# Where the attention output is transposed, and new step orders, in a four-layer attention kernel on 8 cores

## The chip, the cores and the metric

The kernel runs on the 8 cores of one Trainium2 chip. Every core runs the same program on its own eighth of the data and none waits for another, so the time is that of the slowest core. It is device time in microseconds (us), the median of several executions; smaller is better. On each core TensorE (PE, matmuls and transposes into the PSUM memory), VectorE (DVE), ScalarE (ACT) and GpSimd (POOL) each run their own list of instructions in order and wait for one another through semaphores only. SP issues the DMAs.

## What is computed

The input is x, 128 sequences of 64 rows of width 128, with a context of the same shape. It goes through four layer groups, each with attention of 16 heads of width 8; all of it is in float32:

```python
# L0: x += attn(ln(x), causal) @ Wo; x += attn(ln(x), context) @ Wo; x += gelu(ln(x) @ W1) @ W2
# L1: x += rope_attn(rmsnorm(x), context) @ Wo
# L2: x = ln(x + attn(x, causal) @ Wo); x = ln(x + attn(x, context) @ Wo); x = ln(x + gelu(x @ W1) @ W2)
# L3: x += attn(ln(x)) @ Wo; x += attn(ln(x), context) @ Wo; x += gelu(ln(x) @ W1) @ W2
scores = jnp.einsum('bhqd,bhkd->bhqk', q, k) * scale
p = jax.nn.softmax(scores, axis=-1)
o = jnp.einsum('bhqk,bhkd->bqhd', p, v)
```

## The kernel before

A core holds 8 streams of 128 rows (two sequences each) and takes each through 7 attention layers. One stream in one layer is a unit n, so there are 56 units (n = layer times 8 plus stream). The work of a unit is cut into steps that run in different phases j of a software pipeline: j = -3 to 59. In phase j the engines work on the statistics and root of the norm ahead of unit j+3 (pre norm), its QKV product for j+2 (`qkv`), the spread of K over slots for j+1 (`expand`), scores and softmax of j (`scores`, `maximum`, `shift`, `transposes`, `exps`, each in two halves where it says so), the probabilities times V for j-1 (`values`), the output projection and the residual of j-2 (`project`, `residual`), the MLP's first product and gelu of j-3 (`mlp_up`, `gelus`), and its second product of j-4 (`mlp_down`). Only the layers 1, 4 and 6 have an MLP. So the phases 11 to 18, 35 to 42 and 51 to 58 are "MLP phases", in which `mlp_up` runs; here they are called the first, second and third MLP stretch. Phases 3 to 10, 19, 22 and 24 also make the K and V of the context (`make_ctx`).

Each engine's list is this loop over j, with one order of steps for MLP phases and one for the others, both written out by hand. Nothing is reordered at run time. The norm's variance is taken on DVE, its inverse root on POOL (`inverse_root`, L426 and L429), and the row is normed on DVE (L1034, L1035, `pre_norm_end`) or for the MLP of two layers on POOL (L437, `mlp_norm_end`). POOL also adds the biases to x (`attention_bias`, `mlp_bias`, L462 and L465) and expands K (L505).

PE writes four kinds of PSUM bands: the scores; the transposed scores; `ps_back` for `values`, projection and MLP output; and the two that the change touches. `ps_hidden` (512 columns) takes the MLP's first product (L766), the context's products (L840), and in its first 128 columns the transposed attention output of unit j-2 (`turn_attention`, L872), which ACT copies to `attn_t` (L603) for `project` (L745). `ps_wide` takes QKV (L816 to L824), and before it the transposed input of QKV (H) and of the MLP, in its first 256 columns (`turns`, L894), which ACT copies to `turned` (L591, L593, L595). Since `turn_attention` writes in the band of the first product and of the context, it waits for the gelu of j-4 and for the last copy of the context product of the phase before (`ctx_copied`, by L635 for V and L640 for K). ACT's functions gelu and exp need different tables, so each MLP phase has two table loads.

## Time and profile before

| | us |
|---|---|
| median of 3 runs (349.01 to 350.55) | 349.87 |
| the profiled execution, its own time | 349.13 |
| span of its slowest core, core 5 | 347.3 |
| spans of all 8 cores | 341.5 to 347.3 |
| PE busy on core 5 | 300.9 |
| DVE busy | 254.5 |
| ACT busy | 227.4 |
| POOL busy | 187.3 |

The table is of one execution, on its slowest core. Busy time of PE is modelled and overlaps where matmuls are pipelined, so it is read beside what the engine waited for. A phase is seen in the trace by its scores matmuls (L730), the first of which starts each phase; "phase length" below is the time from one such start to the next. A timeline row gives start, duration, engine, line, operation, output, inputs and, in brackets, how long the engine had been idle and what ended that. Rows with "x" and a count hold several instructions in a row.

### The profile page before, as it was taken

The page shows a single profiled execution, that of the slowest core. Times are in us where ns is not written, and L with a number is a line of the kernel's source. Part 1 is how long each engine was busy: PE and PEld are TensorE (multiplying, and loading weights), DVE is VectorE, ACT ScalarE, POOL GpSimd, SP SyncE. Part 2 cuts the span into 40 slices and gives each one's busy share as a digit, 9 for nine tenths or more (in the row PEclk, how much of TensorE's full clock was granted, in tenths as well). Part 3 has the DMA queues.
Part 4 walks back from the last instruction along what each step waited for, and adds up shares of the span by engine and source line. Part 5 has one row for each costly group of instructions (what it writes and reads, how often), then busy time and mean ns, then how long its engine had stood idle before and what let it go on. Part 6 is the DMA issues. An engine that isn't in the chain of part 4 may idle for free.

```text
span 347.3 us, 16653 instructions; the slowest of 8 cores (341.5 to 347.3 us)
## 1 busy us (share of the span) xinstructions
PE 300.9 (87%) x7104; PEld 223.4 (64%) x7104; DVE 254.5 (73%) x693; ACT 227.4 (65%) x531; POOL 187.3 (54%) x363
## 2 busy tenths in 40 slices
PE   2699999898899898999998888999999999899865
PEld 1366656565677676666666656767776766676654
DVE  3457878856879989956788887878878899875420
ACT  2335545778898895455554448999996644798921
POOL 2658465525747664222344357888876554756340
PEclk9999999999999999999999999999999999999975
DMA  7531010320000000000000000000000000000000
GB/s 124 169 83 36 30 37 17 102 83 5 2 4 3 3 4 2 4 4 5 3 4 4 5 4 3 4 2 2 6 2 5 4 5 4 9 12 9 17 10 15
DMA packets 4824, 7.30 MB, mean 21 GB/s; under 512 B 1040, under 2 KB 3856, under 8 KB 4752
## 3 DMA queue, kind: packets, MB, share of 16 engines
q1 hardware_dynamic: 3888, 6.03, 6.4%
q8 instruction: 57, 0.93, 1.1%
q10 hardware_dynamic: 864, 0.21, 0.3%
q14 instruction: 15, 0.12, 0.1%
HBM read 5.72 MB, written 0.52 MB: 18 GB/s over the span
## 4 chain that ended last, share of the span: by engine, by line
PE 65%; DVE 13%; ACT 12%; issue 5%; DMA 1%; POOL 1%; DVEq 1%; SPq 0%; ACTq 0%; POOLq 0%
PE ps_scores_t L859 14%; PE ps_back L800 8%; PE ps_hidden L766 8%; PE ps_back L780 7%; PE ps_scores L730 6%; ACT probs L655 4%; PE ps_wide L822 4%; PE ps_hidden L872 4%; DVE shifted L1091 3%; PE ps_wide L820 3%; DVE row_max L1086 3%; PE ps_back L745 2%; PE ps_hidden L840 2%; PE ps_scores L716 2%; PE ps_hidden L849 2%
## 5 line engine op out<-in xcount | busy, mean ns | idle before, releaser
L655 ACT ACTIVATE probs<-ps_scores_t 128x512 f32<-128x512 f32 x112 | 66.9, 597 | 57.8 <-PE ps_scores_t L859 57.3
L1086 DVE TENSOR_REDUCE row_max<-ps_scores 128x8 f32<-128x512 f32 x112 | 71.5, 679 | 20.9 <-PE ps_scores L730 20.5
L1091 DVE TENSOR_TENSOR shifted<-ps_scores,row_max 128x512 f32<-128x512 f32 x112 | 76.6, 698 | 0.0
L859 PE MATMUL ps_scores_t<-ident,shifted 128*128 128x128 f32 x448 | 72.1, 284 | 3.9 <-DVE shifted L1091 3.1
L859 PEld LDWEIGHTS ps_scores_t<-ident,shifted 128*128 128x128 f32 x448 | 49.4, 142 | 9.3 <-DVE shifted L1091 4.1
L505 POOL TENSOR_TENSOR k_slots<-k_self,slot_mask 128x512 f32<-128x512 f32 x24 | 24.9, 1040 | 39.0 <-ACT k_self L613 32.9
L730 PE MATMUL ps_scores<-k_slots,q_rows 32*32 32x256 f32 x1792 | 42.2, 395 | 0.0
L766 PE MATMUL ps_hidden<-turned,w_mlp 128*128 128x128 f32 x192 | 29.4, 299 | 11.5 <-ACT turned L591 8.9
L766 PEld LDWEIGHTS ps_hidden<-turned,w_mlp 128*128 128x128 f32 x192 | 24.9, 203 | 16.0 <-ACT turned L591 10.5
L505 POOL TENSOR_TENSOR k_slots<-k_ctx,slot_mask 128x512 f32<-128x512 f32 x32 | 33.3, 1040 | 0.0
L465 POOL TENSOR_TENSOR x_bias<-x,rows 128x128 f32<-128x128 f32 x64 | 28.6, 455 | 5.5 <-DVE x L1119 5.5
L649 ACT ACTIVATE gelu<-ps_hidden,vecs 128x128 f32<-128x128 f32 x96 | 27.4, 368 | 4.7 <-PE ps_hidden L766 4.4
L780 PE MATMUL ps_back<-w_mlp,gelu 128*128 128x128 f32 x192 | 28.2, 293 | 2.6 <-ACT gelu L649 2.5
L603 ACT COPY attn_t<-ps_hidden 128x128 f32<-128x128 f32 x56 | 14.9, 267 | 23.1 <-PE ps_hidden L872 23.1
L872 PEld LDWEIGHTS ps_hidden<-ident,attn 128*128 128x128 f32 x56 | 7.8, 139 | 33.0 <-issue 17.4
L649 ACT ACT_TABLE_LOAD x22 | 28.2, 1283 | 0.4
L780 PEld LDWEIGHTS ps_back<-w_mlp,gelu 128*128 128x128 f32 x192 | 25.3, 205 | 3.8 <-ACT gelu L649 3.3
L655 ACT ACT_TABLE_LOAD x21 | 26.9, 1283 | 0.4
L1119 DVE TENSOR_TENSOR x<-ps_back,x_bias 128x128 f32<-128x128 f32 x56 | 17.2, 307 | 13.6 <-issue 9.3
L800 PE MATMUL ps_back<-v_ctx,probs 128*32 128x18 f32 x2048 | 23.6, 187 | 2.9 <-issue 2.9
L872 PE MATMUL ps_hidden<-ident,attn 128*128 128x128 f32 x56 | 18.2, 325 | 9.1 <-DVE attn L1103 3.4
L800 PEld LDWEIGHTS ps_back<-v_ctx,probs 128*32 128x32 f32 x2048 | 20.7, 110 | 8.3 <-issue 5.9
(99 smaller groups left out, 560.1 us busy)
## 6 DMA issues: line engine op xcount, KB each, us to landing
w_mlp<-in_w_mlp SPq DMA_DIRECT2D x3, 512.0 KB, 3.4
rows<-in_rows SPq DMA_DIRECT2D x1, 960.0 KB, 5.7
w_qo<-in_w_qo SPq DMA_DIRECT2D x7, 128.0 KB, 2.1
ctx_t<-in_ctx SPq DMA_DIRECT2D x1, 512.0 KB, 9.4
w_ctx<-in_w_ctx SPq DMA_DIRECT2D x1, 512.0 KB, 10.2
out<-x SPq DMA_DIRECT2D x8, 64.0 KB, 1.6
w_self<-in_w_self SPq DMA_DIRECT2D x3, 128.0 KB, 2.8
x<-in_x SPq DMA_DIRECT2D x1, 384.0 KB, 6.2
```

Source lines behind the costliest of these rows:

```text
L465: pool.tensor_tensor(x_bias[:, s, :], src, rows[:, row, :], ALU.add).then_inc(ready.sem, 1)
L505: pool.tensor_tensor(k_slots[:, c, :, :], src.unsqueeze(1).to_broadcast([P, SLOTS, P]), slot_mask[:, :].unsqueeze(2).to_broadcast([P, SLOT ...
L649: ins = nc.scalar.activation(gelu[:, c, :], ps_hidden[:, c * P:(c + 1) * P], GELU[layer_of(n)], bias=vec(MLP_B1 + m * HCH + c))
L655: nc.scalar.activation(probs[:, 4 * u:4 * u + 4, :], ps_scores_t[:, :] .rearrange("p (h t) -> p h t", t=P), ACT.Exp, scale=SCALE).then_inc ...
L730: ins = nc.tensor.matmul(ps_scores[GROUP * t:GROUP * t + GROUP, g, 0:SLOTS * LEN], q_rows[of_g, c, GROUP * t:GROUP * t + GROUP], k_slots[o ...
L766: ins = nc.tensor.matmul(ps_hidden[:, c * P:(c + 1) * P], w_mlp[:, m, 0, c * P:(c + 1) * P], turned[:, (n - MLP_UP) % 2, MLP_PART, :], sta ...
L780: ins = nc.tensor.matmul(ps_back[:, MLP_Y], gelu[:, c, :], w_mlp[:, MLP[layer_of(n)], 1, c * P:(c + 1) * P], start=c == 0, stop=c == HCH - 1)
L800: ins = nc.tensor.matmul(ps_back[GROUP * g:GROUP * g + GROUP, V_PAIR * p:V_PAIR * p + V_PAIR], probs[:, p, GROUP * g:GROUP * g + GROUP], v ...
L859: ins = nc.tensor.transpose(ps_scores_t[:, q * P:(q + 1) * P], shifted[:, n % 2, u, q * P:(q + 1) * P], ident[:, :])
L872: nc.tensor.transpose(ps_hidden[:, 0:P], attn[:, :], ident[:, :]).then_inc(attn_turned.sem, 1)
L1086: v.tensor_reduce(row_max[:, HALF_HEADS * u:HALF_HEADS * (u + 1)].rearrange("p (g s) -> p g s", s=SLOTS), half(ps_scores, u), AX_X, ALU.ma ...
L1091: v.tensor_tensor(shifted[:, n % 2, u, :].rearrange("p (g s k) -> p g s k", s=SLOTS, k=LEN), half(ps_scores, u), row_max[:, HALF_HEADS * u ...
```

## The change

1. The attention output of j-2 is transposed into columns 256 to 383 of `ps_wide` (`ATTN_PART`), inside `turns(j)`, ahead of H and MLP. All three count one semaphore, `turns_ready`, which is signalled after the last of them; `turn_attention` and its semaphore are gone. `turns` waits for `attn_ready` of j-2; `qkv`, which overwrites the band, now waits for the copy of the attention too.
2. What `turn_attention` waited for moves to where it is needed: `mlp_up(n)` waits for the gelu of n-1 and, at a stretch's first unit, for the context copies; late context products and `fold_bias` get such waits as well.
3. `gelu` has two buffers; `gelus(n)` waits for the second product of n-2.
4. The orders of PE, ACT and POOL are new in both kinds of phase, that of DVE in one place (`shift` of the first half ahead of `mlp_post_norm_begin`). `pairs_gelus` returns False, so the branches under it are never taken and left out here.

```diff
-H_PART, MLP_PART = range(2)
+H_PART, MLP_PART, ATTN_PART = range(3)
-        gelu = sb("gelu", [P, HCH, P])
+        gelu = sb("gelu", [P, 2, HCH, P])
...
 # POOL, MLP phase
                         if exists(j + EXPAND):
                             expand(j + EXPAND)
                         if has_pre_norm(pre):
                             inverse_root(pre, pre_norm)
+                        if exists(out_n) and layer_of(out_n) in MLP_PRE_NORM:
+                            mlp_norm_end(out_n)
...
                 def copy_attention(n):
-                    act.wait_ge(attn_turned.sem, attn_turned.at(n))
-                    nc.scalar.copy(attn_t[:, n % 2, :], ps_hidden[:, 0:P]).then_inc(attn_turned_copied.sem, 1)
+                    act.wait_ge(turns_ready, phases_with_turns(n - OUT))
+                    nc.scalar.copy(attn_t[:, n % 2, :], ps_wide[:, ATTN_PART * P:(ATTN_PART + 1) * P]) \
+                        .then_inc(attn_turned_copied.sem, 1)
...
                 def gelus(n):
                     m = MLP[layer_of(n)]
                     act.wait_ge(hidden_ready.sem, hidden_ready.at(n))
+                    if has_mlp(n - 2):
+                        act.wait_ge(mlp_y_ready.sem, mlp_y_ready.at(n - 2))
...
                 def mlp_up(n):
                     m = MLP[layer_of(n)]
+                    if has_mlp(n - 1):
+                        pe.wait_ge(gelu_ready.sem, gelu_ready.at(n - 1))
                     if stream_of(n) == 0:
+                        wait_ctx_read(n - MLP_UP)
...
+                    if CTX_PHASE[i] > L0_CROSS * STREAMS - MLP_UP:
+                        pe.wait_ge(gelu_ready.sem, gelu_ready.at((L0_CROSS + 1) * STREAMS - 1))
...
-                def turn_attention(n):
-                    pe.wait_ge(attn_ready.sem, attn_ready.at(n))
-                    if has_mlp(n - OUT + MLP_OUT):
-                        pe.wait_ge(gelu_ready.sem, gelu_ready.at(n - OUT + MLP_OUT))
-                    made = [i for i in range(len(CTX_STEPS)) if i in ctx_steps_of(n - OUT - 1)]
-                    if made:
-                        pe.wait_ge(ctx_rotations if ctx_roped(made[-1]) else ctx_copied, ctx_taken(made[-1]))
...
                 def turns(j):
...
+                    if exists(j + OUT):
+                        pe.wait_ge(attn_ready.sem, attn_ready.at(j + OUT))
+                        ins = nc.tensor.transpose(ps_wide[:, ATTN_PART * P:(ATTN_PART + 1) * P], attn[:, :], ident[:, :])
...
                             pe.wait_ge(turned_copied, phases_with_h_turns(j))
+                            if exists(j + OUT):
+                                pe.wait_ge(attn_turned_copied.sem, attn_turned_copied.at(j + OUT))
                             qkv(j + QKV)
```

PE in an MLP phase of the first stretch (phase 15; `v_ctx`, `k_slots` and the like are the context's V and the expanded K). Before:

```order
L730 MATMUL ps_scores<-k_slots,q_rows 32x256 x16
L872 MATMUL ps_hidden<-ident,attn 128x128
L780 MATMUL ps_back<-w_mlp,gelu 128x128 x4
L859 MATMUL ps_scores_t<-ident,shifted 128x128 x4
L894 MATMUL ps_wide<-ident,pre_normed 128x128
L894 MATMUL ps_wide<-ident,mlp_normed 128x128
L745 MATMUL ps_back<-w_qo,attn_t 128x128
L766 MATMUL ps_hidden<-turned,w_mlp 128x128 x4
L800 MATMUL ps_back<-v_ctx,probs 32x18 x32
L859 MATMUL ps_scores_t<-ident,shifted 128x128 x4
L822 MATMUL ps_wide<-turned,w_qo 128x128
```

PE in the same phase, after:

```order
L782 MATMUL ps_scores<-k_slots,q_rows 32x256 x16
L843 MATMUL ps_back<-w_mlp,gelu 128x128 x4
L941 MATMUL ps_wide<-ident,attn 128x128
L956 MATMUL ps_wide<-ident,pre_normed 128x128
L956 MATMUL ps_wide<-ident,mlp_normed 128x128
L924 MATMUL ps_scores_t<-ident,shifted 128x128 x4
L797 MATMUL ps_back<-w_qo,attn_t 128x128
L829 MATMUL ps_hidden<-turned,w_mlp 128x128 x4
L885 MATMUL ps_wide<-turned,w_qo 128x128
L863 MATMUL ps_back<-v_ctx,probs 32x18 x32
L924 MATMUL ps_scores_t<-ident,shifted 128x128 x4
```

The transposes of H and MLP now stand ahead of the second half of the scores' transposes (L859, now L924), and QKV ahead of `values`.

ACT in an MLP phase of the second stretch, from the first copy to the last (`k_self`, `v_self` and `q_rows` are the copies of QKV). Before:

```order
L603 COPY attn_t<-ps_hidden 128x128
L655 ACTIVATE probs<-ps_scores_t 128x512
L591 ACTIVATE turned<-ps_wide,vecs 128x128
L593 COPY turned<-ps_wide 128x128
L649 ACT_TABLE_LOAD
L649 ACTIVATE gelu<-ps_hidden,vecs 128x128 x4
L655 ACT_TABLE_LOAD
L655 ACTIVATE probs<-ps_scores_t 128x512
L614 ACTIVATE k_self<-ps_wide,vecs 128x128
L623 COPY v_self<-ps_wide 64x16x8 x2
L614 ACTIVATE q_rows<-ps_wide,vecs 128x128
```

ACT in such a phase, after:

```order
L632 COPY attn_t<-ps_wide 128x128
L620 ACTIVATE turned<-ps_wide,vecs 128x128
L622 COPY turned<-ps_wide 128x128
L687 ACTIVATE probs<-ps_scores_t 128x512
L681 ACT_TABLE_LOAD
L681 ACTIVATE gelu<-ps_hidden,vecs 128x128 x4
L644 ACTIVATE k_self<-ps_wide,vecs 128x128
L653 COPY v_self<-ps_wide 64x16x8 x2
L644 ACTIVATE q_rows<-ps_wide,vecs 128x128
L687 ACT_TABLE_LOAD
L687 ACTIVATE probs<-ps_scores_t 128x512
```

The copies of `turned` now stand ahead of the softmax's exponentials of the second half, and those of the first half (the last row) behind the three copies of QKV.

POOL in an MLP phase of the first stretch (the root of the MLP's norm is `mlp_rstd`, that of the pre norm `pre_rstd`). Before:

```order
L426 TENSOR_TENSOR mlp_var_eps<-mlp_mean_var,eps 128x1
L429 TENSOR_TENSOR mlp_rstd<-mlp_var_eps,minus_half 128x1
L437 TENSOR_SCALAR mlp_normed<-x,mlp_mean_var,mlp_rstd 128x128
L465 TENSOR_TENSOR x_bias<-x,rows 128x128 x2
L426 TENSOR_TENSOR pre_var_eps<-pre_mean_var,eps 128x1
L429 TENSOR_TENSOR pre_rstd<-pre_var_eps,minus_half 128x1
L505 TENSOR_TENSOR k_slots<-k_ctx,slot_mask 128x512
```

POOL in the same phase, after:

```order
L438 TENSOR_TENSOR mlp_var_eps<-mlp_mean_var,eps 128x1
L441 TENSOR_TENSOR mlp_rstd<-mlp_var_eps,minus_half 128x1
L449 TENSOR_SCALAR mlp_normed<-x,mlp_mean_var,mlp_rstd 128x128
L477 TENSOR_TENSOR x_bias<-x,rows 128x128 x2
L517 TENSOR_TENSOR k_slots<-k_ctx,slot_mask 128x512
L438 TENSOR_TENSOR pre_var_eps<-pre_mean_var,eps 128x1
L441 TENSOR_TENSOR pre_rstd<-pre_var_eps,minus_half 128x1
```

The root of the pre norm is now behind the expansion of K. In phases without an MLP the second half's exponentials stand ahead of the attention's copy on ACT, and its transposes ahead of the attention's on PE.

## Rows read from the trace of the kernel before

**Rows 1.** The page: busy time, share of the span and instructions of each engine.

```profile
PE 300.9 (87%) x7104; PEld 223.4 (64%) x7104; DVE 254.5 (73%) x693; ACT 227.4 (65%) x531; POOL 187.3 (54%) x363
```

**Rows 2.** What PE waited for: waiting line, releaser: us in total, times, longest.

```profile
PE ps_hidden L766 <- ACT turned L591: 8.9, 16, 0.7
PE ps_back L800 <- issue: 7.3, 23, 0.3
...
PE ps_hidden L872 <- ACT v_ctx L635: 3.2, 4, 0.8
...
PE ps_hidden L766 <- ACT turned L593: 2.5, 7, 0.5
```

**Rows 3.** Stretches of core 5, then one of core 4: length, busy time, granted clock.

```profile
54.94:60.20 5.26, 5.26 (x130) 3.47 (x127) 4.15 (x11) 3.21 (x7) 4.38 (x6) 1.00 0.01 3
60.20:78.53 18.33, 15.93 (x381) 10.45 (x379) 13.18 (x40) 13.36 (x27) 7.37 (x16) 1.00 0.26 89
...
84.49:123.25 38.76, 34.45 (x771) 27.97 (x770) 32.11 (x94) 34.91 (x71) 24.64 (x48) 1.00 0.01 3
155.23:184.69 29.46, 27.52 (x775) 19.90 (x771) 22.08 (x53) 16.13 (x51) 11.02 (x19) 1.00 0.02 4
207.59:253.45 45.86, 42.01 (x957) 33.39 (x953) 36.76 (x112) 42.52 (x93) 37.66 (x84) 1.00 0.01 3
294.51:318.45 23.94, 21.25 (x498) 16.75 (x497) 17.89 (x47) 21.17 (x46) 14.56 (x27) 1.00 0.04 11
318.45:347.30 28.85, 20.10 (x258) 16.50 (x257) 7.85 (x26) 13.58 (x32) 8.69 (x18) 0.76 0.04 13
...
316.45:341.50 25.05, 16.22 (x258) 13.09 (x257) 7.85 (x26) 13.58 (x32) 8.71 (x18) 0.99 0.05 15
```

**Rows 4.** Timeline of phase 27, a plain one, which starts at 170.39.

```profile
171.03 0.33 PE L872 MATMUL ps_hidden<-ident,attn 128*128 128x128 f32 x1
...
171.20 0.60 PE L859 MATMUL ps_scores_t<-ident,shifted 128*128 128x128 f32 x4
...
171.84 0.60 ACT L655 ACTIVATE probs<-ps_scores_t 128x512 f32<-128x512 f32 x1 [0.17 <-PE ps_scores_t L859]
172.33 0.26 ACT L593 COPY turned<-ps_wide 128x128 f32<-128x128 f32 x1
...
172.53 0.73 PE L800 MATMUL ps_back<-v_self,probs 128*32 128x18 f32 x64 [0.33 <-issue]
```

**Rows 5.** Timeline of the first MLP stretch, some rows of PE, POOL and DVE.

```profile
107.62 1.16 PE L766 MATMUL ps_hidden<-turned,w_mlp 128*128 128x128 f32 x8 [0.59 <-ACT turned L591]
...
110.25 0.18 DVE L1006 BATCH_NORM_AGGREGATE mlp_mean_var<-mlp_stats 128x2 f32<-128x6 f32 x1
...
111.33 0.29 DVE L1065 TENSOR_TENSOR q_rows<-rope_a,rope_b 128x128 f32<-128x128 f32 x1
111.43 0.86 POOL L437 TENSOR_SCALAR mlp_normed<-x,mlp_mean_var,mlp_rstd 128x128 f32<-128x128 f32 x1
...
112.26 0.87 POOL L465 TENSOR_TENSOR x_bias<-x,rows 128x128 f32<-128x128 f32 x2
...
113.88 1.04 POOL L505 TENSOR_TENSOR k_slots<-k_ctx,slot_mask 128x512 f32<-128x512 f32 x1
...
114.33 0.67 DVE L1034 TENSOR_SCALAR pre_normed<-x,pre_rstd 128x128 f32<-128x128 f32 x1
...
121.03 0.29 DVE L1034 TENSOR_SCALAR pre_normed<-x,pre_rstd 128x128 f32<-128x128 f32 x1
...
122.40 0.29 DVE L1119 TENSOR_TENSOR x<-ps_back,x_bias 128x128 f32<-128x128 f32 x1 [0.48 <-issue]
...
123.09 0.18 DVE L1006 BATCH_NORM_AGGREGATE mlp_mean_var<-mlp_stats 128x2 f32<-128x6 f32 x1
```

**Rows 6.** Timeline of ACT in phase 42, the last of the second MLP stretch.

```profile
260.66 0.60 ACT L655 ACTIVATE probs<-ps_scores_t 128x512 f32<-128x512 f32 x1
...
261.98 0.37 ACT L614 ACTIVATE q_rows<-ps_wide,vecs 128x128 f32<-128x128 f32 x1
```

More of the change, by code:

```diff
@@ L100, in ctx_steps_of @@
     return list(range(first, first + CTX_STEPS_OF.get(j, 0)))
+CTX_PHASE = [phase for phase, n in CTX_STEPS_OF.items() for _ in range(n)]
 def ctx_roped(i):
@@ L143, in turns_of, with turning, pairs_gelus @@
         (H_PART, j + QKV, exists(j + QKV)), (MLP_PART, j + MLP_UP, has_mlp(j + MLP_UP))) if there]
+def turning(j):
+    return bool(turns_of(j)) or exists(j + OUT)
+def pairs_gelus(j):
+    return False
 def turns_h(j):
@@ L333, in phases_with_turns @@
         def phases_with_turns(j):
-            return sum(bool(turns_of(i)) for i in range(PHASES[0], j + 1))
+            return sum(turning(i) for i in range(PHASES[0], j + 1))
         def phases_with_h_turns(j):
@@ L647, in gelus @@
                     act.wait_ge(hidden_ready.sem, hidden_ready.at(n))
+                    if has_mlp(n - 2):
+                        act.wait_ge(mlp_y_ready.sem, mlp_y_ready.at(n - 2))
                     for c in range(HCH):
[L649 removed]
+                        ins = nc.scalar.activation(gelu[:, n % 2, c, :], ps_hidden[:, c * P:(c + 1) * P],
                                                    GELU[layer_of(n)], bias=vec(MLP_B1 + m * HCH + c))
@@ L746, in project, with wait_ctx_read @@
                                      w_qo[:, layer_of(n), O_W, :], start=True, stop=True).then_inc(y_ready.sem, 1)
+                def wait_ctx_read(j):
+                    for roped, read in ((False, ctx_copied), (True, ctx_rotations)):
+                        made = [i for k in range(PHASES[0], j) for i in ctx_steps_of(k) if ctx_roped(i) == roped]
+                        if made:
+                            pe.wait_ge(read, ctx_taken(made[-1]))
                 def fold_bias(layer):
+                    wait_ctx_read(FOLD_AT[layer])
                     pe.wait_ge(qo_loaded[layer], 16)
@@ L944, in _ @@
                             transposes(j, 0)
+                        for i in ctx_steps_of(j)[-1:]:
+                            make_ctx(i)
+                        for layer in V_BIAS:
+                            if j == FOLD_AT[layer]:
+                                fold_bias(layer)
+                    else:
+                        if has_mlp(j + MLP_OUT):
+                            mlp_down(j + MLP_OUT)
+                        if exists(j):
+                            scores(j)
+                        if exists(j - 1):
+                            transposes(j - 1, 1)
+                        if turning(j):
+                            turns(j)
+                        for i in ctx_steps_of(j)[:-1]:
+                            make_ctx(i)
+                        if exists(j + OUT):
+                            project(j + OUT)
+                        if exists(j + VALUES):
+                            values(j + VALUES)
+                        if exists(j):
+                            transposes(j, 0)
                         if exists(j + QKV):
                             pe.wait_ge(turned_copied, phases_with_h_turns(j))
+                            if exists(j + OUT):
+                                pe.wait_ge(attn_turned_copied.sem, attn_turned_copied.at(j + OUT))
                             qkv(j + QKV)
```

136 lines of the change are left out of this document (102 added, 34 removed).

## The prediction

> **What bounds the kernel now.** I read the busy times first. PE is busy 300.9 us of 347.3, 87% [rows 1], and no other engine comes near that over the whole span. So a phase is as long as PE's own work plus what PE waits for. But the share is an average over stretches that differ, so the next view is what PE waited for [rows 2], and the third is the table of stretches [rows 3], divided by their phases.
>
> The waits of PE that the change can reach are few. `mlp_up` (L766) waited for the copy of `turned` 16 times, 8.9 us, and 7 times for its other form, 2.5 us: about 0.56 us in a first or second-stretch phase, 0.36 where only L593 is left. The attention's transpose (L872) waited 4 times for the copy of the context's V, 3.2 us, 0.8 each. And `values` (L800) waited 23 times, 7.3 us, for what the trace calls "issue": 0.33 each, in plain phases. The last is no idle sequencer: in phase 27 `values` starts at 172.53, while the exponentials it reads (L655, from 171.84) let the next ACT instruction start at 172.33 [rows 4].
>
> The stretches give the mean phase. Phases 8 to 10, with two context products each and the 0.8 us wait, take 18.33/3 = 6.11; phase 7, with as many products and no such wait, 5.26. The first MLP stretch (phases 12 to 17) takes 38.76/6 = 6.46, with PE busy 34.45, 89%, and ACT 34.91, 90%; the second (35 to 41) 45.86/7 = 6.55 with ACT busy 42.52, 93%; the third (51 to 54) 23.94/4 = 5.99 with PE at 89%. Plain phases 24 to 29 take 29.46/6 = 4.91 with PE at 93% [rows 3]. So in the MLP stretches a second engine stands right behind PE, and what a PE wait is worth must be asked of the loops through ACT, POOL and DVE.
>
> **Context phases.** The transpose leaves `ps_hidden`, so it no longer waits for the copy of V. Work and ACT's copies stay. With the wait gone, phases 8, 9 and 10 should be like phase 7: 6.11 - 5.26 = 0.85, of which I take 0.82 each, **-2.5**. The fourth wait is at the start of phase 11, the first MLP phase; its 0.8 us go too, since `mlp_up` for the first time has no gelu to wait for: **-0.8**. Next late there would be the QKV copies on ACT, which phase 7 has as well. I see no row against this term; bounds -2.0 and -3.4.
>
> **Plain phases.** PE now turns the scores' second half first, and ACT takes its exponentials ahead of the attention's copy. Before, the attention's transpose began at 171.03 and the scores' transposes at 171.20, exponentials at 171.84 [rows 4]. Now the transposes begin at 171.03, the exponentials at about 171.67; the next ACT instruction follows 0.49 later (172.33 - 171.84, same rows), so the attention's copy runs 172.16 to 172.43 (one of this size takes 0.26, L593), the projection starts at 172.50 and holds PE for some 0.3, and `values` starts at 172.80 instead of 172.53: **+0.27 a phase**. The 0.33 wait for the exponentials is replaced by a longer one for the copy. This counts where PE sets the phase and nothing stands between: phases 2, 5 and 6 (+0.81), 24 to 29 (+1.62), and the first plain ones after the second stretch, 44 to 46 (+0.53, less where DVE is near). Where a context product stands between `turns` and `project` (3, 4, 7 to 10, 22) it covers the copy; in the self attention stretches 19 to 21, 30 to 34 and 47 to 50 DVE sets the pace. Bounds: 0 if the copy slips in before, 0.37 if it starts only at the exponentials' end. Sum **+2.96**.
>
> **First MLP stretch.** PE no longer waits for `turned`: H and MLP are turned ahead of the scores' second half (0.6 us of work) and ACT copies them before the exponentials, so the 0.59 us before L766 [rows 5] is covered. What is late next is one of two loops. (a) Through the MLP's norm: from `mlp_up` to the statistics' end it was 110.25 - 107.62 = 2.63; QKV, some 0.5, now stands in between, since the residual on DVE waits for `values`; root and `mlp_normed` until POOL's next instruction 112.26 - 110.25 = 2.01; turning, copy and `mlp_up` again some 0.95. That is 6.1. (b) Through POOL: 1.18 from the statistics to `mlp_normed`, 0.83 to the biases, 0.87 for these, 1.0 for `k_slots`, and only now the root of the pre norm, 0.93 to DVE's `pre_normed`; from there to the next statistics 123.09 - 121.03 less the 0.48 that DVE idled there, 1.58 [rows 5]. Sum 6.39, or 6.35 with the overlap of POOL's instructions. The longer one sets the phase: 6.35 for 6.46, six times, **-0.7**. Leaving the stretch, in phase 18, I give **-0.25** for the wait that is gone and DVE taking over.
>
> The unsure item in (b) is `pre_normed`. Beside `k_slots` it took 0.67, where `k_slots` was at its end 0.29 [rows 5]. Now it runs beside `mlp_normed`. DVE's L1065 started at 111.33 and ran beside `mlp_normed` for 0.29, as it does alone, so I take 0.29. The Trainium skill, "GPSIMD Engine Reference", section "1. Specifications", says that GpSimd's path to SBUF is shared with VectorE, with contention for VectorE instructions that have two SBUF inputs or run in a two-port mode. L1065 has two SBUF inputs and shows none, `pre_normed` beside `k_slots` does; by the rule the loop would be 6.73, and the sum of the whole change would be that of the slower rival below.
>
> **Second MLP stretch.** From phase 38 ACT also copies K, V and Q of a self attention. It was busy for 93% of the whole stretch [rows 3], and the first three phases lack these copies, so in the others it is as good as full. The change takes nothing off ACT (same instructions, another order), so phases 38 to 41 stay: 0. In 35 to 37 loop (b), with the biases in another place, gives about what stands there: 0, bounds -1.5 and +1. On leaving the stretch the new order costs: the first half's exponentials of phase 42 began at 260.66, ahead of three copies; these ran from 0.50 after that, 261.16, to 261.98 + 0.37 = 262.35, 1.2 us [rows 6]. Now they come between gelu and table load, so they start 1.2 later. Some 0.25 of that is covered by PE's values: **+0.95**, bounds 0 and +2.
>
> **Third MLP stretch.** The wait of 0.36 on four phases goes, -1.4; in the first two phases the late exponentials stand behind the Q copy with nothing to absorb it, 0.45 each, +0.9: **-0.5**. The last phases (from 318.45) have the same order of work for what is left: 0.
>
> **The sum:** -2.5 - 0.8 + 2.96 - 0.7 - 0.25 + 0.95 - 0.5 = -0.84 us on the profiled execution of 349.13 (span 347.3). The median of the runs is 0.74 above it; so 349.87 - 0.84 = **349.0**.
>
> **Rivals.** (1) PE alone sets the MLP phases: the loops have slack that I don't see. Then the first stretch gives 6 x 0.59 = -3.5 instead of -0.7, phases 35 to 37 give -1.5, leaving the stretch costs nothing instead of 0.95, and the third gives -1.4 instead of -0.5: 2.8 + 1.5 + 0.95 + 0.9 = 6.15 more, 342.9. For it: PE's busy share. Against: ACT at 90 and 93% in the same stretches.
> (2) The plain phases cost nothing, since the copy comes before the exponentials in time or their cost is hidden: 2.96 less, 346.0. Against it: the rows of phase 27 leave no slack.
> (3) Slower: POOL's late root decides. If `pre_normed` takes 0.67 beside `mlp_normed`, the loop is 6.73: the first stretch gives +1.6 instead of -0.7, phases 35 to 37 +1.0, the third 4 x 0.4 = +1.6 instead of -0.5. That adds 2.3 + 1.0 + 2.1 = 5.4: 354.4. It turns the sign of the whole from a loop of about 6.5 on. For it: the row of 0.67. Against: L1065.
> (4) The clock at the end. From phase 55 core 5 took 28.85 with a mean granted clock of 0.76, core 4 25.05 with 0.99, for the same work [rows 3]: 3.8 us. Full clock is the 2.4 GHz level and half is 1.2. Another order could end or start this earlier: 345.2, or 352.8. The Trainium skill, "TensorE: Matmul & The Clock Gate", section "What's actually happening", has the clock follow how busy the array is; the last phases' order doesn't change, so I give this little.
>
> **Chances.** The forecast's case 0.42 (of it 0.10 below 348.1, 0.28 within, 0.04 above), (1) 0.18 and (2) 0.10, both faster, (3) 0.22 (0.04 of it mild enough to be within), (4) 0.08, half each way. A measurement of this kernel tells about 0.5%, 1.75 us, from no change. So faster 0.10 + 0.18 + 0.10 + 0.04 = 0.42, same 0.28 + 0.04 = 0.32, slower 0.04 + 0.18 + 0.04 = 0.26. The range takes in (2), both sides of (4) and half of (1) and of (3): 344.8 to 352.8. The forecast's own range is 347 to 350.9.
>
> **What the changed profile would show.** Right: the wait of the attention's transpose for `v_ctx` is gone and phases 8 to 10 last near 5.3; phases 12 to 17 last 6.3 to 6.4, with DVE's `pre_normed` waiting for POOL's `pre_rstd`; in plain phases `values` waits some 0.6 and phases 25 to 29 last 5.03 instead of 4.76; the exponentials of phase 42's first half are late. Wrong: phases 12 to 17 near 5.9 would be rival (1), near 6.7 rival (3); `values` no later than 2.14 after a plain phase's start would be (2); a granted clock under 1 before phase 55 would be a matter of its own.

## The result, and the profile after

The changed kernel took 351.75 us (median of 20 runs, 348.62 to 352.96), the kernel before 349.78 (20 runs, 347.73 to 350.69): ratio 1.0049, 95% interval 1.0028 to 1.0069. So it is slower by 1.7 us as the ratio has it, by 2.0 as the medians have it, where 0.8 us less was forecast. The time lies in the stated range of 344.8 to 352.8, though outside the forecast's own of 347 to 350.9, and the sign was wrong. All ratios here are of executions in the fast state; two executions of variants, of 367.37 and 361.32 us, in which the cores of one die showed a lower clock, are left out of them.

The one profiled execution hardly shows it: 349.61 us and a span of 347.6, 0.3 more than before. The table of stretches shows why. Here are the phases that [rows 3] has of before, then phases 42, 43 to 50 and the tail, on the same core 5 (stretch, length, busy time of PE, PEld, DVE, ACT and POOL with counts, granted clock, DMA share, GB/s):

```profile
59.74:75.87 16.13, 16.13 (x380) 10.40 (x379) 12.51 (x37) 13.08 (x27) 7.99 (x16) 1.00 0.35 101
75.87:80.65 4.78, 4.78 (x121) 3.50 (x119) 3.65 (x10) 4.55 (x10) 3.06 (x6) 1.00 0.00 2
80.65:118.39 37.74, 34.12 (x771) 27.59 (x771) 30.23 (x93) 35.03 (x72) 24.58 (x48) 1.00 0.01 3
118.39:126.45 8.06, 6.93 (x139) 5.64 (x138) 6.53 (x22) 7.43 (x15) 4.56 (x9) 1.00 0.01 2
151.07:183.06 31.99, 28.19 (x775) 19.74 (x771) 22.72 (x53) 15.54 (x51) 11.16 (x20) 1.00 0.01 4
205.87:251.68 45.81, 42.18 (x958) 33.14 (x954) 36.63 (x109) 42.05 (x94) 36.87 (x82) 1.00 0.01 3
251.68:260.16 8.48, 7.32 (x147) 5.99 (x146) 6.10 (x19) 8.27 (x19) 6.32 (x14) 1.00 0.02 5
260.16:295.40 35.24, 30.40 (x912) 21.74 (x911) 31.86 (x83) 17.21 (x50) 18.80 (x36) 1.00 0.01 3
295.40:318.76 23.36, 20.59 (x499) 16.34 (x498) 16.29 (x45) 20.51 (x44) 14.67 (x28) 1.00 0.04 11
318.76:347.60 28.84, 19.44 (x258) 16.25 (x257) 7.84 (x26) 14.44 (x35) 8.69 (x18) 0.75 0.04 13
```

In order, against before: phases 8 to 10 took 16.13 for 18.33, the first MLP stretch 37.74 for 38.76, phases 24 to 29 took 31.99 for 29.46, the second stretch 45.81 for 45.86, the third 23.36 for 23.94, the tail 28.84 for 28.85. Not in [rows 3]: phase 11 took 4.78 for 5.96, phase 18 took 8.06 for 7.63, phase 42 took 8.48 for 7.60, and phases 43 to 50 took 35.24 for 33.46. From phase 2 on, core 5 needs 322.07 us (347.6 less a start at 25.53), before 320.33 (347.3 less 26.97): +1.74, as the runs show. The missing 1.4 us are at the start: phase 1 took 5.59 us in this execution and 6.88 in that of before. Its work is the same, but its first matmuls run slower (1.16 us for the 32 scores matmuls that take 0.71 later on), up to 22.9 in this execution and up to 26.2 in that of before, though the granted clock reads 1.00 in both; over the cores of one execution phase 1 lasts 4.7 to 7.4 us. The 20 executions of the kernel before differ by up to 3.0 us, so two single spans can't show 1.7. Phases in the middle can: on all eight cores phases 2 to 54 take 291.4 to 292.2 us before and 293.2 to 294.1 after, 2.0 more in the mean.

What PE waited for after, against [rows 2]:

```profile
PE ps_back L797 <- ACT attn_t L632: 14.0, 24, 0.7
PE ps_back L843 <- DVE attn L1193: 12.2, 18, 1.8
...
PE ps_hidden L829 <- ACT turned L622: 0.4, 1, 0.4
```

The three waits that the prediction named are gone: `mlp_up` (now L829) lost 11.4 us of waiting, down to 0.4, the attention's transpose its 3.2 us for `v_ctx`, `values` its 7.3. Two new ones are larger: the projection (L797) waits 24 times, 0.58 each, for the copy of the attention, in plain phases (the prediction had this wait in front of `values`), and the second MLP product (L843) 18 times, 12.2 us in all, for DVE to finish the attention.

Phase 27, a plain one that starts at 167.50, against [rows 4]:

```profile
168.01 0.27 ACT L643 COPY q_rows<-ps_wide 128x128 f32<-128x128 f32 x1
...
168.15 0.66 PE L924 MATMUL ps_scores_t<-ident,shifted 128*128 128x128 f32 x4
...
168.64 0.27 PE L941 MATMUL ps_wide<-ident,attn 128*128 128x128 f32 x1
...
168.84 0.60 ACT L687 ACTIVATE probs<-ps_scores_t 128x512 f32<-128x512 f32 x1 [0.56 <-PE ps_scores_t L924]
169.34 0.26 ACT L632 COPY attn_t<-ps_wide 128x128 f32<-128x128 f32 x1
...
169.65 0.49 PE L797 MATMUL ps_back<-w_qo,attn_t 128*128 128x128 f32 x2 [0.62 <-ACT attn_t L632]
...
170.07 0.74 PE L863 MATMUL ps_back<-v_self,probs 128*32 128x18 f32 x64
```

From the phase's start: exponentials at 1.34, copy 1.84, projection 2.15, `values` 2.57. Before, `values` was at 2.14. The mechanism is the predicted one, but it costs 0.43, not 0.27. The transpose (168.64) follows the scores' transposes without a wait: the Q row's copy out of the wide bank (168.01 and 0.27) is done by then.

Phase 15 of the first MLP stretch, against [rows 5]:

```profile
100.48 1.13 PE L843 MATMUL ps_back<-w_mlp,gelu 128*128 128x128 f32 x8 [0.48 <-DVE attn L1193]
...
104.34 0.29 DVE L1124 TENSOR_SCALAR pre_normed<-x,pre_rstd 128x128 f32<-128x128 f32 x1 [0.61 <-POOL pre_rstd L441]
...
105.16 0.29 DVE L1209 TENSOR_TENSOR x<-ps_back,x_bias 128x128 f32<-128x128 f32 x1
```

DVE waits for POOL's late root, as predicted, and PE waits 0.48 for the attention. Phases 15 and 16 last 6.28; the POOL loop was put at 6.35.

### The profile page after: what moved, and what is told of

It reads as the page before. It is cut to its first block, busy times and chain, and to the rows that moved or that the text cites. A ratio compares the mean times of both kernels' runs of the same rounds, so it can differ in the third digit from the quotient of the medians.

```text
span 347.6 us, 16719 instructions; the slowest of 8 cores (343.7 to 347.6 us)
## 1 busy us (share of the span) xinstructions
PE 299.6 (86%) x7104; PEld 219.7 (63%) x7104; DVE 253.1 (73%) x693; ACT 224.8 (65%) x531; POOL 187.8 (54%) x363
## 4 chain that ended last, share of the span: by engine, by line
PE 68%; ACT 12%; DVE 9%; issue 5%; POOL 3%; DMA 1%; DVEq 1%; ACTq 0%; POOLq 0%
PE ps_scores_t L924 14%; PE ps_back L863 9%; PE ps_scores L782 7%; PE ps_back L843 7%; PE ps_hidden L829 6%; PE ps_back L797 6%; ACT probs L687 5%; PE ps_wide L885 5%; PE ps_wide L883 3%; PE ps_hidden L914 3%; PE ps_hidden L905 2%; PE ps_scores L768 2%; PE ps_wide L956 2%; ACT gelu L681 2%; PE ps_wide L879 2%
## 5 line engine op out<-in xcount | busy, mean ns | idle before, releaser
L924 PE MATMUL ps_scores_t<-ident,shifted 128*128 128x128 f32 x448 | 73.4, 287 | 3.5 <-DVE shifted L1181 1.6
L1181 DVE TENSOR_TENSOR shifted<-ps_scores,row_max 128x512 f32<-128x512 f32 x112 | 75.7, 689 | 0.0
L924 PEld LDWEIGHTS ps_scores_t<-ident,shifted 128*128 128x128 f32 x448 | 47.8, 142 | 22.2 <-issue 18.0
L843 PE MATMUL ps_back<-w_mlp,gelu 128*128 128x128 f32 x192 | 29.0, 297 | 15.6 <-DVE attn L1193 12.2
L782 PE MATMUL ps_scores<-k_slots,q_rows 32*32 32x256 f32 x1792 | 41.0, 395 | 0.0
L843 PEld LDWEIGHTS ps_back<-w_mlp,gelu 128*128 128x128 f32 x192 | 24.9, 202 | 25.1 <-ACT gelu L681 17.5
L797 PE MATMUL ps_back<-w_qo,attn_t 128*128 128x128 f32 x112 | 26.2, 316 | 16.0 <-ACT attn_t L632 14.0
L797 PEld LDWEIGHTS ps_back<-w_qo,attn_t 128*128 128x128 f32 x112 | 16.9, 190 | 27.2 <-ACT attn_t L632 22.9
L477 POOL TENSOR_TENSOR x_bias<-x,rows 128x128 f32<-128x128 f32 x64 | 28.9, 459 | 3.9 <-DVE x L1209 3.9
L681 ACT ACTIVATE gelu<-ps_hidden,vecs 128x128 f32<-128x128 f32 x96 | 27.4, 369 | 4.9 <-PE ps_hidden L829 4.7
L829 PE MATMUL ps_hidden<-turned,w_mlp 128*128 128x128 f32 x192 | 28.3, 293 | 0.4 <-ACT turned L622 0.4
L829 PEld LDWEIGHTS ps_hidden<-turned,w_mlp 128*128 128x128 f32 x192 | 24.9, 203 | 2.2 <-issue 0.8
L885 PE MATMUL ps_wide<-turned,w_qo 128*128 128x128 f32 x112 | 25.0, 306 | 0.0
L438 POOL TENSOR_TENSOR pre_var_eps<-pre_mean_var,eps 128x1 f32<-128x1 f32 x32 | 6.1, 189 | 34.5 <-DVE pre_mean_var L1096 34.5
L441 POOL TENSOR_TENSOR pre_rstd<-pre_var_eps,minus_half 128x1 f32<-128x1 f32 x40 | 22.1, 552 | 3.1
```

Of the source, the lines that this page charges most:

```text
L681: ins = nc.scalar.activation(gelu[:, n % 2, c, :], ps_hidden[:, c * P:(c + 1) * P], GELU[layer_of(n)], bias=vec(MLP_B1 + m * HCH + c))
L782: ins = nc.tensor.matmul(ps_scores[GROUP * t:GROUP * t + GROUP, g, 0:SLOTS * LEN], q_rows[of_g, c, GROUP * t:GROUP * t + GROUP], k_slots[o ...
L797: nc.tensor.matmul(ps_back[:, Y], attn_t[:, n % 2, :], w_qo[:, layer_of(n), O_W, :], start=True, stop=True).then_inc(y_ready.sem, 1)
L829: ins = nc.tensor.matmul(ps_hidden[:, c * P:(c + 1) * P], w_mlp[:, m, 0, c * P:(c + 1) * P], turned[:, (n - MLP_UP) % 2, MLP_PART, :], sta ...
L843: ins = nc.tensor.matmul(ps_back[:, MLP_Y], gelu[:, n % 2, c, :], w_mlp[:, MLP[layer_of(n)], 1, c * P:(c + 1) * P], start=c == 0, stop=c = ...
L885: ins = nc.tensor.matmul(ps_wide[:, Q_COLS], w_qo[:, layer, Q_W, :], tokens, start=True, stop=True)
```

## The experiments

The lengths below are of core 4 in each run. In phases 8 to 10, 12 to 17, 24 to 29 and 42 the cores of one run agree within 0.2 us; in 38 to 41 and 43 to 50 they differ by up to 1 us and more. On core 4 the kernel before has 18.33, 38.77 and 29.46 us for phases 8 to 10, 12 to 17 and 24 to 29, the changed kernel 16.13, 37.74 and 31.98.

### The order in plain phases, undone

```diff
 # PE, plain phase
+                        if turning(j):
+                            turns(j)
                         if exists(j - 1):
                             transposes(j - 1, 1)
-                        if turning(j):
-                            turns(j)
 # ACT, plain phase
+                        if exists(j + OUT):
+                            copy_attention(j + OUT)
                         if exists(j - 1):
                             exps(j - 1, 1)
-                        if exists(j + OUT):
-                            copy_attention(j + OUT)
```

> In plain phases alone, PE turns attention and H ahead of the second half's transposes (as before the change, though in the wide bank) and ACT copies the attention ahead of the exponentials. Theory (the order puts the attention's copy and the projection behind the exponentials, 0.42 us in each PE-bound plain phase): phases 25 to 29 fall from 5.19 to 4.9 to 5.0; not all of it, since a turn into the wide bank must wait for the copy of the Q row, about 0.8 us into the phase. Total 1.5 to 3 us under the changed kernel. Rival (the wide bank or the new waits cost it, whatever the order): phases 25 to 29 stay at 5.1 or more.

Ratio to before 1.0009 (0.9985 to 1.0033), so 0.4% under the changed kernel, with intervals that just overlap. Phases 8 to 10, 12 to 17, 24 to 29, then 43 to 50:

```profile
58.94:75.06 16.12, 16.12 (x380) 10.40 (x378) 12.49 (x37) 13.08 (x27) 7.98 (x16) 1.00 0.30 101
79.86:117.62 37.76, 34.13 (x772) 27.60 (x771) 30.22 (x93) 35.01 (x72) 24.65 (x48) 1.00 0.01 3
149.90:180.97 31.07, 28.58 (x775) 19.99 (x771) 22.63 (x53) 16.11 (x51) 11.18 (x20) 1.00 0.01 4
...
258.52:293.71 35.19, 30.17 (x912) 21.94 (x911) 31.48 (x83) 17.89 (x50) 18.68 (x36) 1.00 0.01 3
```

Phases 24 to 29 fall by 0.9 of the 2.5 us, and 43 to 50 not at all. Phases 26 to 29 last 5.04 to 5.13, above the 5.0 expected and near the 5.1 of the rival: the order was only part of it. The row that tells the rest is of PE in phase 45, which starts at 268.56:

```profile
269.50 0.37 ACT L644 ACTIVATE q_rows<-ps_wide,vecs 128x128 f32<-128x128 f32 x1
...
269.92 0.33 PE L941 MATMUL ps_wide<-ident,attn 128*128 128x128 f32 x1 [0.65 <-ACT q_rows L644]
```

The transpose of the attention begins 1.36 us into the phase; in the kernel before, in the same phase, it began 0.65 in (268.93, phase start 268.28). It may not write in the wide bank before ACT has copied the last of QKV out of it, which is the Q row. In a layer with own K and V, that is the third of three copies.

### Only the copy on ACT ahead

```diff
 # ACT, plain phase
-                        if exists(j - 1):
-                            exps(j - 1, 1)
                         if exists(j + OUT):
                             copy_attention(j + OUT)
+                        if exists(j - 1):
+                            exps(j - 1, 1)
```

> Only ACT's order in plain phases: the attention's copy ahead of the second half's exponentials; PE's order as changed. Theory (copy behind exponentials): the copy starts some 1.55 us into the phase instead of 1.84, the projection runs beside the exponentials, values starts at 2.3 instead of 2.57, phases 25 to 29 last 4.92 to 5.0. Rival (PE's order costs it): nothing changes, 5.19.

Ratio 0.9999 (0.9978 to 1.0021). Phases 24 to 29:

```profile
150.89:182.08 31.19, 28.68 (x775) 19.99 (x771) 22.71 (x53) 15.55 (x51) 11.19 (x20) 1.00 0.02 4
```

0.8 us back in these six, nearly all that the former run gave; phases 25 to 29 last 5.03 to 5.12, just above what was expected. So ACT's order alone gives this much back, and some 1.7 us of the 2.5 remain with either edit.

### The bank, undone, with the new orders

```diff
-                        ins = nc.tensor.transpose(ps_wide[:, ATTN_PART * P:(ATTN_PART + 1) * P], attn[:, :], ident[:, :])
 # behind new waits for gelu (j-4), the context copies of j-1 and the folded bias
+                        ins = nc.tensor.transpose(ps_hidden[:, 0:P], attn[:, :], ident[:, :])
 # ACT copies from ps_hidden again; make_ctx:
+                    if exists(CTX_PHASE[i] + OUT):
+                        pe.wait_ge(attn_turned_copied.sem, attn_turned_copied.at(CTX_PHASE[i] + OUT))
```

> All orders of the changed kernel, but the attention is turned into the up product's bank again, with the waits for that bank. Theory A (orders alone make both the gain and the loss): phases 8 to 10 at 5.4, 25 to 29 at 5.19, MLP phases as changed, time within 0.5 us of the changed kernel. Theory B (the bank makes the gain): phases 8 to 10 back to 6.0 or 6.1 and phase 11 later by 0.8 us, 2 to 3 us slower than the changed kernel.

Ratio 1.0223 (1.018 to 1.0266), some 6 us above the changed kernel where 2 to 3 were expected. The same three stretches:

```profile
61.22:79.83 18.61, 16.91 (x380) 10.34 (x379) 12.17 (x34) 13.30 (x27) 7.97 (x16) 1.00 0.30 87
85.21:123.00 37.79, 34.13 (x771) 27.60 (x770) 30.24 (x93) 35.05 (x72) 24.64 (x48) 1.00 0.01 3
156.56:188.54 31.98, 28.19 (x774) 19.74 (x770) 22.71 (x53) 15.54 (x51) 11.17 (x20) 1.00 0.01 4
```

Theory B holds for the context phases: 18.61, all of the gain gone. Two waits share it: the transpose waits for `v_ctx` again, 4 times, 1.4 us in all (3.2 before), and with a context product ahead of the projection that product now waits for the attention's copy, 7 times, 3.7 us, also in phases 3, 4, 7 and 22. So in this order the hidden bank is worse than in the old one, and of the 2.5 us between 18.61 and 16.13 the wait for `v_ctx` is the smaller part. But the MLP stretch stays at 37.79, the plain phases at 31.98 and phase 42 at 8.49: with the new orders the bank makes no difference there.

### The bank, with the old orders

```diff
 # ACT, MLP phase
                         if exists(j + OUT):
                             copy_attention(j + OUT)
-                        if turns_of(j):
-                            copy_turned(j)
                         if exists(j - 1):
                             exps(j - 1, 1)
+                        if turns_of(j):
+                            copy_turned(j)
...
 # likewise on PE and POOL: the orders of before, turns(j) with the attention behind transposes(j - 1, 1);
 # on ACT also exps(j, 0) ahead of copy_rows; DVE keeps its one new order
```

> The attention is turned in the wide bank together with H and MLP, but every engine goes by the step orders of before, the turn standing behind the second half's transposes. Theory: phases 8 to 10 at 5.3 to 5.4; 25 to 29 at 4.9 to 5.0; the first MLP stretch (phases 12 to 17) at 6.4 again, since the copy of the MLP's input stands behind the exponentials; leaving the second stretch costs nothing. Time 1 to 3 us under the kernel before. Rival (new orders are needed for the move to pay): slower than before by 1 us or more.

Ratio 1.0463 (1.0413 to 1.0513): the rival, and by far.

```profile
61.04:78.45 17.41, 16.30 (x380) 10.40 (x378) 12.69 (x37) 13.08 (x27) 7.37 (x16) 1.00 0.29 93
83.92:125.82 41.90, 35.64 (x771) 28.11 (x770) 32.12 (x94) 35.03 (x71) 24.69 (x48) 1.00 0.01 3
158.79:189.98 31.19, 28.69 (x774) 19.99 (x770) 22.72 (x53) 15.54 (x51) 11.18 (x20) 1.00 0.02 4
```

Phases 8 to 10, expected at 5.3 to 5.4, last 5.80: the move alone gives 0.9 of the 2.2 us. With no context product between the turn and the projection, the projection waits for the attention's copy (0.35 in phase 9). The MLP stretch, expected at 6.4 a phase, takes 6.98. So with the old orders the move costs 3.1 us there (likely since the attention is turned behind the transposes and all its copies come later), and the new orders get this back and 1.0 more.

### The exponentials ahead of the copies, in MLP phases

```diff
 # ACT, MLP phase
                         gelus(j + MLP_UP)
+                        if exists(j):
+                            exps(j, 0)
                         if exists(j + QKV) and not is_rope(j + QKV):
                             copy_rows(j + QKV)
...
-                        if exists(j):
-                            exps(j, 0)
```

> The changed kernel, but in MLP phases ACT takes the first half's exponentials ahead of the copies of QKV, as before the change. Theory: only leaving the second stretch is touched: phase 42 falls from 8.47 to about 7.6, the rest stays; 0.8 us in all. Rival (phase 42 is long for another reason, POOL's or PE's order): it stays above 8.3.

In the one run (353.86 us beside a median of 348.91 for the kernel before), phases 12 to 14 rise from 5.99, 6.25, 6.42 to 6.62, 6.62, 6.85, while 15 to 17, whose Q rows DVE copies, keep 6.28, 6.28 and 6.53. Phases 7 to 54 take 269.39 us instead of 264.33. Phase 42:

```profile
255.45:264.50 9.05, 7.67 (x146) 6.07 (x146) 6.10 (x19) 8.31 (x18) 5.88 (x13) 1.00 0.02 5
```

It rises to 9.05 from 8.48. So late exponentials alone are not the cause of the loss on leaving the second stretch: with them early again it doesn't shrink. What they cost by themselves this run can't tell, since in the wide bank it makes another wait:

```profile
PE ps_wide L941 <- ACT q_rows L643: 2.6, 6, 0.6
...
PE ps_wide L941 <- ACT q_rows L644: 2.1, 6, 0.5
```

The attention's transpose waits for the Q row's copy, as soon as that is late. Bank and orders can be told apart in phase 42 as well: 7.60 before, 8.49 with the new orders in the hidden bank, 8.25 with the old ones in the wide bank. So the new orders cost the 0.9 us there whatever the bank; which of them does it no run shows.

### The two loops of the MLP stretch

```diff
 # POOL, MLP phase (both runs)
+                        if has_pre_norm(pre):
+                            inverse_root(pre, pre_norm)
                         if exists(j + EXPAND):
                             expand(j + EXPAND)
-                        if has_pre_norm(pre):
-                            inverse_root(pre, pre_norm)
 # PE, MLP phase (second run only): qkv(j + QKV) behind values(j + VALUES)
```

> The changed kernel, but in MLP phases POOL takes the pre norm's root ahead of the expansion of K. If POOL's late root alone sets the first MLP stretch (the loop of the prediction), phases 12 to 17 fall from 6.29 to 6.0 or less. If PE's own chain from values through DVE's residual and attention to the second MLP product is as long, they stay within 0.1 of 6.29 and only DVE's wait of 0.61 for pre_rstd goes.

> The changed kernel, but in MLP phases POOL takes the root first and PE takes values ahead of QKV. Theory (two loops of equal length set the first stretch: POOL's late root, and values behind QKV to the attention for which the second product waits): only both together shorten it, phases 12 to 17 to 5.8 to 6.0, 1.5 to 3 us in all stretches. Rival (ACT or the MLP's norm sets it): above 6.2.

Phases 12 to 17 of the first (root alone), then of the second (root and `values`):

```profile
80.30:117.57 37.27, 33.79 (x772) 27.46 (x771) 31.99 (x93) 35.01 (x72) 24.63 (x48) 1.00 0.02 4
```

```profile
80.03:116.05 36.02, 33.83 (x772) 27.66 (x771) 31.85 (x94) 34.89 (x72) 24.64 (x48) 1.00 0.01 3
```

The root alone gives 0.5 (one run, 351.71 us), and phases 15 and 16 keep 6.28 and 6.27; phases 13 and 14 do fall, by 0.26 and 0.20. In phase 15 of that run `pre_normed` comes 0.7 us earlier, but DVE's residual then waits for `values` and starts where it did, 5.87 into the phase:

```profile
104.35 0.29 DVE L1209 TENSOR_TENSOR x<-ps_back,x_bias 128x128 f32<-128x128 f32 x1 [0.23 <-issue]
```

Both edits give 1.7: phases 15 and 16 fall to 5.82 and 5.95, and phase 18 to 7.22. So one loop of this stretch is that from `values` through DVE's residual, statistics and attention to the second MLP product, which I had only in part. That POOL's late root, which I had, makes a second one of about the same length is read from the rows of phase 15 above, where DVE works without a gap from `pre_normed` at 104.34 to the attention; a run with `values` ahead alone, which would show it, was not made. As a whole the second kernel is no better than the changed one (ratio to before 1.0052, 1.0028 to 1.0076): over the cores phases 38 to 41 take 27.9 to 28.9 us instead of 27.4 to 27.9, and phases 43 to 50 at least 36.1 instead of 35.2 to 35.6.

### The scores ahead of the second product

```diff
 # PE, plain phase
+                        if exists(j):
+                            scores(j)
                         if has_mlp(j + MLP_OUT):
                             mlp_down(j + MLP_OUT)
-                        if exists(j):
-                            scores(j)
```

> The changed kernel, but in plain phases PE takes the scores ahead of the second MLP product (which exists only in the first plain phase after a stretch: 19, 43, 59). Theory: leaving a stretch costs because the second product of phase 43 waits 0.56 for the attention and the scores stand behind it; with the scores first they start as soon as the Q row is copied, phase 42 falls from 8.47 to 7.6 or less, of which part may come back in phase 43 (5.27), so that 42 and 43 together fall from 13.74 to 13.3 or less; likewise 18 and 19 (13.19). Rival (the second product is needed for the next statistics, so that its place makes no difference): the two sums stay within 0.2.

Phases 42 and 43 of the changed kernel, then of this one:

```profile
252.22:260.69 8.47, 7.33 (x146) 6.00 (x145) 6.10 (x19) 8.24 (x19) 6.32 (x14) 1.00 0.02 5
260.69:265.96 5.27, 4.25 (x121) 3.11 (x120) 5.00 (x13) 2.47 (x6) 3.11 (x7) 1.00 0.01 3
```

```profile
251.54:258.39 6.85, 6.28 (x139) 5.04 (x138) 5.82 (x18) 6.67 (x16) 5.47 (x13) 1.00 0.01 4
258.39:265.33 6.94, 5.37 (x129) 4.07 (x129) 5.23 (x14) 4.05 (x8) 3.91 (x9) 1.00 0.02 5
```

13.74 against 13.79 (one run, 350.19 us): the border moves, the sum doesn't. The rival holds. What leaving the second stretch costs, 0.9 us in phase 42, is not in the place of the scores. In the trace of the changed kernel the second product waits for the attention twice there, 0.48 and 0.56, where the kernel before had no such wait. That this is the cause is argued, not shown.

### The bank chosen by phase

```diff
+def in_wide(j):
+    return has_mlp(j + MLP_UP) or bool(ctx_steps_of(j - 1)) and 8 <= j <= 10
...
 # elsewhere, on PE ahead of transposes(j - 1, 1):
+                    nc.tensor.transpose(ps_hidden[:, 0:P], attn[:, :], ident[:, :]).then_inc(attn_turned, 1)
 # and on ACT copy_attention ahead of exps(j - 1, 1); POOL as changed
```

> The attention is turned in the wide bank only in MLP phases and in phases 8 to 10; in all other phases in the hidden bank, alone and first, with the orders of before on PE and ACT there. POOL keeps its changed orders. Theory (the wide bank makes the turn wait for the copy of the Q row in plain phases, and everything hangs on that): phases 8 to 10 keep 5.4, phase 11 4.8, first stretch 6.29, phases 25 to 29 go back to 4.77, 44 to 46 to 4.2 mean; 3 to 4.5 us under the changed kernel, 1.5 to 2.5 under the kernel before. Rival (POOL's order costs the plain phases): 25 to 29 above 5.0.

Ratio 0.9938 (0.9918 to 0.9959), 2.2 us under the kernel before. The three stretches, then 43 to 50:

```profile
58.58:74.74 16.16, 16.16 (x380) 10.40 (x378) 12.54 (x38) 13.08 (x27) 7.99 (x16) 1.00 0.32 100
79.50:117.31 37.81, 34.08 (x771) 27.60 (x770) 30.29 (x93) 35.05 (x72) 24.62 (x48) 1.00 0.01 3
149.78:179.43 29.65, 27.71 (x775) 20.11 (x771) 22.06 (x53) 16.10 (x51) 11.10 (x19) 1.00 0.02 4
...
256.71:289.84 33.13, 29.81 (x912) 22.04 (x911) 30.62 (x82) 17.69 (x50) 18.59 (x35) 1.00 0.02 4
```

The gains of phases 8 to 17 stay and the whole loss of the plain phases is gone; 44 to 46 take 4.44 each, not the 4.2 expected, but 48 to 50 are shorter than before. POOL kept its new order, so that order costs them next to nothing (0.2 us in 24 to 29). The third stretch is back at 23.95, as before the change: its gain of 0.6 is lost, most of it in phase 51 (5.94 before, 5.58 changed, 6.10 here), though nothing was edited in that stretch.

### And the first stretch with values and root first

> The attention in the wide bank in MLP phases and 8 to 10 alone (as in the run with the bank by phase), and in the first MLP stretch POOL takes the root first and PE takes values ahead of QKV. Theory (two effects that add up): phases 12 to 17 at 36.0 instead of 37.7 in all and phase 18 at 7.2 instead of 8.05, some 2.3 us under the run with the bank by phase, so 4.5 under the kernel before. Rival (what the first stretch gains is given back in phase 19 and after): under 1.5.

> As the run before it, and PE takes the scores ahead of the second MLP product in plain phases. If leaving a stretch costs for that order, phases 42 and 43 (8.48 + 4.76) and 18 and 19 (7.2 + 5.1) give another 0.5 to 1.0 us; if not, it is equal to the run before it within 0.3 us.

These put the two edits of the MLP stretch above on the kernel with the bank by phase, under `j < 2 * STREAMS + 3` alone, the second with the scores ahead as well. The first has a ratio to before of 0.9863 (0.9818 to 0.9908, 4 runs), the second 0.9896 (0.9857 to 0.9935). Phases 12 to 17 and phase 18 are 36.02 and 7.22 in the first; phase 19 is 4.86 as in the run before, so nothing is given back there. The theory of two effects that add up holds: the first is 4.8 us under the kernel before, the lowest ratio of all. The scores ahead give no more: 0.5 to 1.0 was expected or the same within 0.3, and the second kernel is 0.3% slower, with intervals that overlap.

## Why the prediction was wrong, point by point

**Context phases and phase 11: right.** -2.2 measured for -2.5 predicted, and -1.2 for -0.8. The transpose's wait for `v_ctx` is gone, and phases 8 to 10 last 5.38. It takes both the bank and the order: the move alone gave 0.9, the order alone nothing. That a context product covers the attention's copy, as the prediction said of these phases, is the other part.

**Plain phases: mis-sized, and this makes the sign.** Predicted +2.96. Measured on core 5: +0.32 in phase 2, +0.85 in 5 and 6, +0.27 in 19, +2.53 in 24 to 29, -0.09 in 30 to 34, +1.78 in 43 to 50; in all +5.66, and phases 25 to 29 last 5.19, not 5.03. Two errors. The step "the projection starts at 172.50 and holds PE for some 0.3": it starts 2.15 us into the phase, 0.04 later than I had, and holds PE for 0.42, from 169.65 to 170.07. The step before it had the exponentials at 1.28; they came at 1.34. So a phase pays 0.43. I had no row for the 0.3, though the trace of before had 0.46 for these two matmuls:

```profile
171.75 0.46 PE L745 MATMUL ps_back<-w_qo,attn_t 128*128 128x128 f32 x2
```

And the step "0.53 for 44 to 46, elsewhere DVE sets the pace": phases 43 to 47 paid 0.54, 0.32, 0.45, 0.43 and 0.37, and 30 and 33 paid 0.43 and 0.27. Only 31, 32 and 48 to 50 got shorter, by 0.08 to 0.51. Of the 2.7 us missed, 1.3 is the size in phases 2, 5, 6 and 24 to 29, 0.7 in 44 to 46, and 0.8 phases that I had left out, most of them as paced by DVE. There is also a wait that I listed nowhere among the change's costs: turning in the wide bank waits for the Q row's copy out of it. In the changed kernel it costs nothing here, since the new order turns later than that, but it is why the old order alone doesn't bring the phases back. Order and bank can be told apart (us, core 4):

| | old orders, hidden bank | old, wide | new, hidden | new, wide |
|---|---|---|---|---|
| phases 8 to 10 | 18.3 | 17.4 | 18.6 | 16.1 |
| phases 12 to 17 | 38.8 | 41.9 | 37.8 | 37.7 |
| phases 24 to 29 | 29.5 (29.7 with the bank by phase) | 31.1, 31.2 | 32.0 | 32.0 |
| phase 42 | 7.6 | 8.25 | 8.5 | 8.5 |

In the hidden bank the new order costs 2.3 to 2.5 us in phases 24 to 29, in the wide bank 0.9, since there the old order has to wait for the bank itself, which costs 1.4 to 1.6. Only both undone give the phases back. In the MLP stretch the new orders make the gain in either bank; the wide bank pays in the context phases and phase 11 alone.

**First stretch: size near, one loop of two.** -1.0 for -0.7 in phases 12 to 17, and DVE waits for `pre_rstd` as said. But 0.9 of it falls in phases 12 to 14; the steady phases 15 and 16 gave 0.1 each, 6.28 for 6.38. And the second loop, (a), I ended at the MLP's norm with 6.1; it also runs through DVE's attention, for which the second product waits, and with that it is as long, 6.28 with the root out of the way. Phase 18 went the other way: +0.43 for -0.25. `pre_normed` takes 0.29, as I took, but for another reason: it no longer runs beside any work of POOL. In phase 43 on core 4, where it does run beside `k_slots` (263.66 to 264.70), it takes 0.98:

```profile
263.66 1.04 POOL L517 TENSOR_TENSOR k_slots<-k_self,slot_mask 128x512 f32<-128x512 f32 x1
...
263.80 0.98 DVE L1125 TENSOR_SCALAR pre_normed<-x,pre_mean_var,pre_rstd 128x128 f32<-128x128 f32 x1
```

Alone, as at 257.04 in the same trace, it takes 0.35. The Trainium skill, "GPSIMD Engine Reference", section "1. Specifications", has GpSimd's SBUF interfaces shared with VectorE, with contention for some of VectorE's instructions; this row agrees, 0.98 for 0.35. It ends 0.08 after `k_slots`, as the one of 0.67 in [rows 5] does, so what it pays goes by how much of `k_slots` is left when it starts. The row that I set against this, L1065 at 0.29, is weaker than I had it: it started 0.10 ahead of `mlp_normed`, not behind it. The rival that I built on it needed the overlap, and the new order took the overlap away.

**Second stretch: the number right, the cause not borne out.** 0 for 0 inside, +0.88 on leaving for +0.95. But the exponentials ahead of the copies made it worse, not better, so the cause I gave doesn't hold by itself, and that the number fits is luck; the scores ahead changed nothing. The table has the new orders as the cause, not the bank. The wait of the second product for the attention is a likely part, not shown.

**Third stretch: the number by luck; tail: right.** -0.58 for -0.5. But the working had +0.09 each in phases 51 and 52 (-0.36 and +0.45) and -0.36 each in 53 and 54; measured are -0.36, -0.12, +0.09 and -0.18, and with the old plain phases ahead of it the gain is gone. The tail took 28.84 for 28.85, at a granted clock of 0.75 for 0.76.

**The sum.** Context -3.4 with phase 11, plain +5.7, first stretch with 18 -0.6, second +0.8, third -0.6: +1.9, less 0.2 in phases 3, 4 and 7, is the +1.74 of core 5. So the step that failed is the term for the plain phases: +2.96 where +5.66 was measured. With 0.43 in place of 0.27 in the nine phases alone, the same working gives +0.6, slower. Rival (3), the slower one, was not what happened: its loop of 6.73 stayed at 6.28.

## What to carry to other kernels

When an operation moves to another buffer, list who still reads that buffer at the moment of its old start, and place it by that in every kind of phase; a buffer that is free in one stage is the last one free in another, and the choice may then be made by stage. When an order and a buffer change together, undo each alone and both: here neither alone brought the plain phases back. A term that repeats in many phases needs a row for each of its parts: 0.16 us too little in nine of them was 1.4 us, more than the 0.8 that was forecast for the whole. And a stall that goes from one instruction of an engine (11.4 us at `mlp_up`) may stand in front of another (12.2 us at the second product): follow the loop around until it closes, through every engine.
